# The second head pair's queries copied by ScalarE, one weight chunk loaded later, and GpSimd's power moved ahead of the bias split

## The chip, the cores and the metric

One core of a Trainium2 chip runs the whole kernel in one launch. The metric is the device time of one execution in microseconds (us); before the change it is 155.54 us, the median of 3 runs (155.25 to 155.56).

The engines are named as in the profile: PE is TensorE (PEld its weight loads), DVE is VectorE, ACT is ScalarE, POOL is GpSimd, SP is the sync engine, which here issues nearly all DMAs. Each engine runs its own instruction stream in order, and waits only where its stream has a wait on a semaphore.

## The reference, cut to what matters

The input is 512 rows of 128 features and a 512 x 512 adjacency matrix. Two layers of two blocks each update the rows, each block behind a layer norm:

```
x = x + gnn0(layernorm(x), adj)   # 8 heads of 16: softmax(q k / 4, masked by adj) v, then Wo, bo
x = x + ffn0(layernorm(x))        # H = gelu(x W1 + b1); softmax gate; one of 8 experts: p_e (H Wd[e] + bd[e])
x = x + gnn1(layernorm(x), adj)   # cosine attention over the same adjacency
x = x + ffn1(layernorm(x))        # top 2 of 8 experts, each gelu(x W1[e] + b1[e]) W2[e] + b2[e]
```

The change touches the first attention (`gnn0`), the step from it to `ffn0`, and the loading and splitting of the weights `Wd` of `ffn0`.

## The kernel before, in words

**Number format.** Most matmuls are made of products of rounded operands: a value is split in a high part (a rounded copy) and a low part (the rest), and high x high, high x low and low x high are summed. "Splitting" a weight chunk (`split`, L445) is one POOL instruction for the high part (L450) and two for the low part (L453, L454). A chunk is 128 x 512, 256 KB. Chunks 0 to 7 are `Wd`; the others are the experts' weights of the last block. SP loads them in groups (`LOADS`, L61) with a semaphore for a group, and a split waits for its whole group.

**Attention scores.** The 8 heads are handled as 4 pairs p = 0 to 3, the 512 query rows as two halves hf = 0 and 1. That makes 8 steps k = 4 hf + p of 4 units each, 32 units n. For each unit PE computes a score tile of 128 query rows by 512 keys (`score_a`, L1346; rows `ps<-k_st,q_st 96x512`), and DVE adds the mask and takes the row maximum in one instruction (`row_max`, L926). Two PSUM banks alternate, so `score_a(n)` waits for row maximum n - 2. After the 4 units of a step DVE writes the negated maxima (`negate_max`, L936), PE transposes them (`negmax_rows`, L1371), ACT copies them into the queries as extra rows (`max_into_queries`, L597), and PE computes the scores a second time, transposed, with mask and maximum in the same sum (`score_b`; rows `maskT<-identb` and `q_st<-k_st`), whose exponentials ACT takes (`exponentials`, L606). PE's stream is woven by hand: one `score_a` of the next step, then one quarter of `score_b` of this one.

**Stacking.** `score_a` multiplies three stacked blocks of 32 rows: queries [high, high, low] against keys [high, low, high]. For heads 0 and 1 the stacked form comes straight from the projection. For the others the projection is made once for all heads (`project_hi` on ACT gives `proj_hi`, which is tile `h_hi`; `low_part` on DVE gives `proj_lo`, which is tile `h_lo`), and DMAs inside SBUF move each head's rows into the blocks of `k_st` and `q_st` (`stack`, L328). Keys take 3 DMAs for a head, queries 3 for a pair. SP issues most of them, one after another (L382 to L396); ACT issues three: block 0 of head 3's keys, and the two high blocks of pair 1's queries. Pair 1 is first needed by `score_a(4)`. `first_ones(2)` and `(3)` (ACT, L589) write the row that picks the maximum for heads 2 and 3.

**Weights.** SP issues chunks 0 and 1 ahead of the stacking DMAs (`FRONT_CHUNKS`), chunks 2 and 3 behind them, then `late_sb` (988.5 KB: Wo, W1, gate weights), chunks 4 to 7, the biases `bd` (into tile `part`), and chunks 8 to 12. POOL splits chunks 0 to 7 in a row from 23.5 us on, then W1, and then makes `xbo` = x + bo (L509), which DVE's `first_rows(0)` (L958) needs.

**From attention to ffn0.** For the first two row tiles DVE adds the projection to `xbo` (L958), takes statistics (L875, L884) and writes the variance into `base` (L887). POOL raises it to the power -1/2 (`power("ln2a")`, L442) and DVE scales the rows (L894). PE transposes them (`rows_back(0)`, L1456), ACT and DVE make the high and low part, and PE computes the hidden layer (`first_hidden(0)`). `hidden_first` on ACT (L627) applies Gelu into tile `part`. The biases lie in the same tile, so ACT waits for `bd_made` before its first Gelu; `bd_made` is signalled by POOL's low part of the biases (L514), for which ACT wrote the high part earlier (L693). POOL's order here is: W1, `xbo`, biases' low part, gate weights (L518, L519), `power("ln2a")`, wait for the scaled rows, gate weights of the last block (L523, L524), splits of chunks 8 to 13, `power("ln2b")` for the other two tiles, splits of 14 to 20.

Of the kernel before, what the change touches and what calls it, by code (L numbers as in the profile page):

```python
# [56 lines left out]
WD_CHUNKS = 2 * KT  # L57
SLOTS = 12
EARLY_CHUNKS = SLOTS + 1
FRONT_CHUNKS = 2  # L60
LOADS = [(0, 2), (2, 4), (4, 6), (6, 8), (8, 10), (10, 12), (12, 13), (13, 15), (15, 17), (17, 19), (19, 21), (21, 24)]  # L61
LOAD_OF = {c: i for i, (a, b) in enumerate(LOADS) for c in range(a, b)}


# [38 lines left out]
def build(nc, x, adj, early, late, rows, ones, bd, chunks, out):  # L103
# [16 lines left out]
    with ExitStack() as ctx:  # L120
# [143 lines left out]
        def tok(t):  # L264
# [5 lines left out]

        names = """ld_x ld_base ld_all ld_keys ld_wv ld_late ld_rows ld_ones ones_made ones_first st_out mask_made msg_made identb_made
            sel_made ln1 ln2 ln4 fr pr_mm pr_hi pr_lo v_mm v_made v_biased xT1_tr xT1 mt_tr mt_made sa
            rowmax negm_made nm_tr nm_in sb_mm exp1 pv1 o_copied o_tr o_normed at_tr at_copied op_mm x1_made
            xT2_tr xT2_lo xT2 h0_mm h0_act h0_hi h0_lo lg0_mm lg0_shift lg0_act gate0 gm2 combined
            f_tr f_copied kq_mm q_copied kq_ss kq_max kq_root kq_normed kq_tr
            kq_copied at2_mm exp2 pv2 x3_made xT4_tr xT4_hi xT4_lo y_half h_mm h_act h_hi_s h_hi_a
# [62 lines left out]
        def stack_keys_hi(eng, h, blocks=(0, 2)):  # L339

            eng.wait_ge(S["pr_hi"], PROJ_NO["k"] + 1)
            for b in blocks:
                stack(eng, key_rows(h, b), proj_hi[h * DH:(h + 1) * DH, 0, :], keys_stacked(h))
# [12 lines left out]
        def stack_queries_lo(eng, p):  # L356
            eng.wait_ge(S["pr_lo"], PROJ_NO["q"] + 1)
            stack(eng, q_st[2 * BLOCK:3 * BLOCK, p, :], proj_lo[p * BLOCK:(p + 1) * BLOCK, 1, :], stacked[2 * p])

        @block.sync  # L360
        def _(sp):
            sp.dma_start(x_sb[:, :, :], x.rearrange("p (t d) -> p t d", t=T)).then_inc(S["ld_x"], 16)
            c = early_cols("e1", "wk0")
            sp.dma_start(early_sb[:, c], early[:, c]).then_inc(S["ld_keys"], 16)
            c = early_cols("ident", "wq0")
            sp.dma_start(early_sb[:, c], early[:, c]).then_inc(S["ld_base"], 16)
            adj_t = adj.rearrange("(t p) n -> t p n", p=P)
            sp.dma_start(adj_sb[:, 0, :], adj_t[0]).then_inc(ld_adj[0], 16)
            c = early_cols("wk", "fb1")
            sp.dma_start(early_sb[:, c], early[:, c]).then_inc(S["ld_all"], 16)  # L370
            c = early_cols("wv", "wv")
            sp.dma_start(early_sb[:, c], early[:, c]).then_inc(S["ld_wv"], 16)
            for t in range(1, T):
                sp.dma_start(adj_sb[:, t, :], adj_t[t]).then_inc(ld_adj[t], 16)
            b = slice(3 * BLOCK, 4 * BLOCK)
            staged_ones = big[b, H:2 * H - 4, :]
            sp.dma_start(staged_ones, ones.rearrange("p (h n) -> p h n", h=H - 4)).then_inc(S["ld_ones"], 16)
            sp.dma_start(rows_sb[:, :], rows.partition_broadcast(P)).then_inc(S["ld_rows"], 16)
            for c in range(FRONT_CHUNKS):
                load_chunk(sp, c)  # L380

            sp.wait_ge(S["zeroed_k"], 1)  # L382
            stack_keys_hi(sp, 2)
            stack_keys_lo(sp, 2)
            stack_queries_lo(sp, 1)
            stack_keys_hi(sp, 3, (2,))
            stack_keys_lo(sp, 3)
            stack_queries_hi(sp, 2)
            stack_queries_lo(sp, 2)
            sp.wait_ge(S["ld_ones"], 16)  # L390
            stack(sp, k_st[b, 4:H, :], staged_ones, S["ones_made"])
            stack_queries_hi(sp, 3)
            stack_queries_lo(sp, 3)
            stack_keys_hi(sp, 7)
            stack_keys_lo(sp, 7)
            for c in range(FRONT_CHUNKS, 4):  # L396
                load_chunk(sp, c)
            sp.dma_start(late_sb[:, :], late).then_inc(S["ld_late"], 16)
            for c in range(4, 8):
                load_chunk(sp, c)  # L400
            sp.dma_start(bd_sb, bd.partition_broadcast(2 * BLOCK)).then_inc(S["ld_bd"], 16)
            for c in range(8, SLOTS):
                load_chunk(sp, c)

            sp.wait_ge(S["mask_made"], T)
            load_chunk(sp, SLOTS)
            sp.wait_ge(S["ld_late"], 16)
            sp.dma_start(sel[:, :, :].rearrange("p e m -> p (e m)").bitcast(F32), l_("sel")).then_inc(S["sel_made"], 16)

            sp.wait_ge(S["sb_mm"], STEPS * 2)  # L410
            for c in range(EARLY_CHUNKS, 19):
                load_chunk(sp, c)
            sp.wait_ge(S["pv1"], 4)
            for c in range(19, N_CHUNKS):
                load_chunk(sp, c)
            sp.wait_ge(S["out_made"], 1)
            store(sp, 0)

        @block.gpsimd
        def _(pool):  # L420
# [82 lines left out]
            for c in range(WD_CHUNKS):  # L503
# [4 lines left out]
            nc.gpsimd.tensor_tensor(w1_lo, l_("w1"), w1_hi, ALU.subtract).then_inc(S["w1_made"], 1)  # L508
            nc.gpsimd.tensor_tensor(xbo[:, :, :], x_sb[:, :, :], r_("bo").unsqueeze(1).to_broadcast([P, T, D]),  # L509
                                    ALU.add).then_inc(S["xbo_made"], 1)  # L510
            low = slice(BLOCK, 2 * BLOCK)
            pool.wait_ge(S["bd_hi"], 1)
            pool.wait_ge(S["xbo_made"], 1)
            nc.gpsimd.tensor_tensor(bd_st[low, :], bd_sb[low, :], bd_st[low, :], ALU.subtract)\  # L514
                .then_inc(S["bd_made"], 1)
            pool.wait_ge(S["bd_made"], 1)
            wg = l_("wg0").rearrange("p (k e) -> p k e", k=KT)
            then(nc.gpsimd.tensor_scalar(wg_st[:, :, 0:E], wg, 1.0, 0.0, ALU.mult, ALU.add))  # L518
            nc.gpsimd.tensor_tensor(wg_st[:, :, E:2 * E], wg, wg_st[:, :, 0:E], ALU.subtract)\  # L519
                .then_inc(S["wg_made"], 1)  # L520
            power("ln2a")
            pool.wait_ge(S["ln2"], 2)
            then(nc.gpsimd.tensor_scalar(wg1_st[:, 0:E], l_("wg1"), 1.0, 0.0, ALU.mult, ALU.add))  # L523
            nc.gpsimd.tensor_tensor(wg1_st[:, E:2 * E], l_("wg1"), wg1_st[:, 0:E], ALU.subtract)\  # L524
                .then_inc(S["wg1_made"], 1)
            for c in range(WD_CHUNKS, 14):
                split(c)
            power("ln2b")
            pool.wait_ge(S["ln2"], 4)
            for c in range(14, 21):  # L530
                split(c)
            power("f0")
            split(21)
# [28 lines left out]
        def _(act):  # L562
# [19 lines left out]
            def mask_copy(hf, n=slice(0, T)):  # L582
                act.wait_ge(S["mt_tr"], hf + 1)
                nc.scalar.copy(maskT[:, n, half_cols(hf)], ps[:, MT_BANKS[hf], :].bitcast(BF16)
                               .rearrange("p (n q) -> p n q", n=T)[:, n, :]).then_inc(S["mt_made"], 1)

            def first_ones(h):
                b = slice(3 * BLOCK, 4 * BLOCK)
# [68 lines left out]
            turned(1)  # L657
            project_hi("k", proj_hi[:, 0, :], e_("bk"))
            act.wait_ge(S["zeroed_k"], 1)
            stack_keys_hi(act, 3, (0,))  # L660
            project_hi("q", proj_hi[:, 1, :], e_("bq"))
            project_hi("q0b", q_st[:, 0, half_cols(1)], e_("bq0"), half_cols(1))
            stack_queries_hi(act, 1)
            values_copy(0)
            first_ones(2)
            mask_copy(0)
            max_into_queries(0)
            values_copy(1)
            first_ones(3)
            exponentials(0)  # L670
            max_into_queries(1)
            exponentials(1)
            exponentials(2)
# [3 lines left out]
            for k in range(2, STEPS):  # L677
                if k == 5:
                    outputs_copy(0, 1)
                if k == 6:  # L680
                    attended_copy(0)
                    act.wait_ge(S["wkq_mm"], 1)
                    nc.scalar.copy(l_("wkq"), ps[:, 7, 2 * P:4 * P]).then_inc(S["wkq_made"], 1)
                if k == 2:
                    mask_copy(1, slice(2, T))
                exponentials(2 * k)
                if k + 1 < STEPS:
                    max_into_queries(k + 1)
                if k == 3:
                    outputs_copy(0, 0)  # L690
                if k == 4:
                    act.wait_ge(S["ld_bd"], 16)
                    nc.scalar.copy(bd_st[0:2 * BLOCK, :], bd_sb).then_inc(S["bd_hi"], 1)  # L693
                exponentials(2 * k + 1)
            rows_high(0)

            act.wait_ge(S["warmed"], 1)
# [605 lines left out]
        def _(pe):  # L1303
# [42 lines left out]
            def score_a(n):  # L1346

                hf, p, t, a = a_unit(n)
                if p == 0:
                    pe.wait_ge(S["pr_lo"], PROJ_NO["q0b" if hf else "q0a"] + 1)  # L1350
                elif hf == 0 and n % 2 == 0:

                    h = 2 * p + a
                    pe.wait_ge(keys_stacked(h), 16 * STACK_DMAS)
                    if a == 0:
                        pe.wait_ge(stacked[h], 16 * (STACK_DMAS if h in POOL_HEADS else 2 * STACK_DMAS))
                if n >= 2:
                    pe.wait_ge(S["rowmax"], n - 1)
                b = slice(0, 3 * BLOCK)
                mm(ps[:, n % 2, :], q_st[b, p, tok(t)], k_st[b, 2 * p + a, :]).then_inc(S["sa"], 1)  # L1360
# [118 lines left out]
            score_a(3)  # L1479
            mask_back(0)  # L1480
            values(1)
            negmax_rows(0)
            score_a(4)
            score_a(5)
            for i in range(4):
                score_b(0, i)
# [467 lines left out]
```

## Time and profile before

| | value |
|---|---|
| median of the runs | 155.54 us |
| profiled execution, its own time | 155.69 us |
| its span | 153.9 us |
| outside the span | 1.79 us |
| PE busy | 145.8 us, 95% |
| DVE, ACT, POOL busy | 116.0, 97.5, 89.2 us |
| granted clock of PE | full in all 40 slices |
| DMA | 12.61 MB, mostly in slices 0 to 15; slice 6 (23.1 to 26.9 us) moves 348 GB/s |

The span runs from the first to the last instruction of the profiled execution; the 1.79 us outside it are start and end. All times quoted from the trace are counted from the span's start. Because a busy PE includes the pipelined ends of matmuls, the places where PE stood still are read from the idle times in brackets of the timeline and from the distance between starts.

### The profile page before, as it was taken

What the parts mean: (1) busy time and instruction counts of PE and PEld (TensorE: products, weight loads), DVE (VectorE), ACT (ScalarE), POOL (GpSimd) and SP (SyncE); (2) the same over time, 40 slices, a digit from 0 to 9 for tenths busy, and PEclk for the clock granted to TensorE, in tenths of its full rate; (3) what the DMA queues carried; (4) which work ended last, traced back from release to release, by engine and by line L of the source; (5) the groups of instructions that cost most, each with busy time, mean ns of one, the idle gap of its engine ahead of it and who ended that gap; (6) DMA issues with size and microseconds to landing.
All of it is one profiled execution on the core that took longest, in us unless ns stands there. A gap on an engine that the chain in (4) does not pass through costs nothing.

```text
span 153.9 us, 2682 instructions
## 1 busy us (share of the span) xinstructions
PE 145.8 (95%) x854; PEld 109.6 (71%) x854; DVE 116.0 (75%) x330; ACT 97.5 (63%) x196; POOL 89.2 (58%) x126
## 2 busy tenths in 40 slices
PE   7898899999998999999999999989999999999991
PEld 2246576556685678887778988577888888888890
DVE  3779799768564279759989962627998999998973
ACT  3267669358589885279434367659894876876900
POOL 8879999969997999699578370530000033213030
PEclk9999999999999999999999999999999999999999
DMA  4997749996001965000000000000000000000002
GB/s 168 331 266 199 159 94 348 340 273 242 11 0 34 296 215 211 0 0 0 6 0 0 0 0 4 0 0 0 0 2 6 0 0 0 0 0 0 4 0 68
DMA packets 6925, 12.61 MB, mean 82 GB/s; under 512 B 1088, under 2 KB 1984, under 8 KB 6848
## 3 DMA queue, kind: packets, MB, share of 16 engines
q1 hardware_dynamic: 6224, 11.86, 24.9%
q0 software_dynamic: 288, 0.30, 0.9%
q10 hardware_dynamic: 400, 0.30, 0.7%
q8 instruction: 7, 0.11, 0.3%
q14 instruction: 6, 0.05, 0.1%
HBM read 10.22 MB, written 0.26 MB: 68 GB/s over the span
## 4 chain that ended last, share of the span: by engine, by line
PE 59%; POOL 11%; DMA 8%; DVE 7%; SPq 6%; ACT 3%; issue 3%; POOLq 1%; DVEq 0%; ACTq 0%
PE ps L1305 57%; DMA w_raw<-in_chunks 6%; SPq L328 5%; POOL w_lo L453 2%; POOL w_lo L454 2%; DMA x_sb<-in_x 2%; POOL w_hi L450 2%; POOL root L442 2%; POOL bd_st L514 2%; ACT big L829 1%; SPq L316 1%; DVE w_hi L1210 1%; DVE xn L894 1%; POOLq L120 1%; POOL w_adj L508 1%
## 5 line engine op out<-in xcount | busy, mean ns | idle before, releaser
L476 POOL TENSOR_TENSOR o_sb<-o_sb,part 128x512 f32<-128x512 f32 x5 | 6.9, 1382 | 39.4 <-DVE part L1251 33.3
L926 DVE CUSTOM_DVE_ANT_0 ps<-ps,mask 128x512 f32<-128x512 f32 x32 | 22.1, 702 | 5.3 <-PE ps L1305 5.1
L829 ACT ACTIVATE big<-ps,early_sb 128x512 f32<-128x512 f32 x32 | 20.7, 682 | 7.1 <-PE ps L1305 7.1
L606 ACT ACTIVATE big<-ps 128x1024 f32<-128x1024 f32 x16 | 16.4, 1026 | 6.6 <-PE ps L1305 6.3
L1305 PE MATMUL ps<-q_st,k_st 128*128 128x256 f32 x64 | 18.3, 374 | 0.0
L1305 PE MATMUL ps<-k_st,q_st 96*128 96x512 f32 x32 | 14.2, 455 | 1.7 <-DVE mx L926 1.1
L1305 PE MATMUL ps<-maskT,identb 128*128 128x512 bf16 (+3 forms) x42 | 15.0, 357 | 0.0
L1305 PE MATMUL ps<-w_hi,h_hi 128*128 128x512 f32 (+1 forms) x36 | 14.1, 391 | 0.0
L1210 DVE TENSOR_TENSOR h_lo<-big,h_hi 128x512 fp32r<-128x512 f32 x16 | 12.6, 811 | 1.2 <-ACT h_hi L837 0.9
L1305 PE MATMUL ps<-w_lo,h_hi 128*128 128x512 f32 (+1 forms) x36 | 13.2, 367 | 0.0
L1305 PEld LDWEIGHTS ps<-q_st,k_st 128*128 128x128 f32 x64 | 12.5, 195 | 0.8
L1210 DVE TENSOR_TENSOR w_hi<-big,w_hi 128x512 fp32r<-128x512 f32 x16 | 12.4, 811 | 0.5 <-ACT w_hi L837 0.3
L1073 DVE SCALAR_TENSOR_TENSOR x<-ps,gate,x 128x128 f32<-128x128 f32 x32 | 11.2, 350 | 1.0
L1305 PE MATMUL ps<-w_hi,h_lo 128*128 128x512 f32 (+1 forms) x36 | 11.9, 372 | 0.0
L442 POOL TENSOR_TENSOR root<-base,minus_half 128x1 f32<-128x1 f32 (+2 forms) x10 | 6.5, 658 | 8.3 <-DVE base L1178 5.3
L453 POOL TENSOR_TENSOR w_lo<-w_raw,w_hi 128x256 fp32r<-128x256 f32 x12 | 8.8, 737 | 1.0
L1305 PEld LDWEIGHTS ps<-k_st,q_st 96*128 96x128 f32 x32 | 5.9, 188 | 4.6 <-issue 2.0
L454 POOL TENSOR_TENSOR w_lo<-w_raw,w_hi 128x256 fp32r<-128x256 f32 x12 | 9.2, 763 | 0.0
L450 POOL TENSOR_SCALAR w_hi<-w_raw 128x512 fp32r<-128x512 f32 x12 | 7.6, 631 | 1.2 <-DMA w_raw<-in_chunks 1.2
L1305 PE MATMUL ps<-big,v_sb 128*32 128x256 f32 x128 | 7.9, 383 | 0.0
L485 POOL TENSOR_SCALAR mask<-adj_sb 128x512 bf16<-128x512 int32 x4 | 7.7, 1929 | 0.3
L1305 PEld LDWEIGHTS ps<-maskT,identb 128*128 128x128 bf16 x42 | 4.1, 98 | 5.0 <-issue 3.1
(267 smaller groups left out, 406.7 us busy)
## 6 DMA issues: line engine op xcount, KB each, us to landing
w_raw<-in_chunks SPq DMA_DIRECT2D x12, 256.0 KB, 6.9
adj_sb<-in_adj SPq DMA_DIRECT2D x4, 256.0 KB, 4.9
k_raw<-in_chunks SPq DMA_DIRECT2D x4, 256.0 KB, 3.2
big<-in_chunks SPq DMA_DIRECT2D x4, 256.0 KB, 3.1
late_sb<-in_late SPq DMA_DIRECT2D x1, 988.5 KB, 8.0
sel<-late_sb SPq DMA_DIRECT2D x1, 512.0 KB, 9.7
q_raw<-in_chunks SPq DMA_DIRECT2D x2, 256.0 KB, 4.6
early_sb<-in_early SPq DMA_DIRECT2D x1, 387.0 KB, 3.2
```

The lines of the kernel that those rows point to most:

```text
L328: eng.dma_start(dst.bitcast(F32), src.bitcast(F32)).then_inc(done, 16)
L442: nc.gpsimd.tensor_tensor(root[:, a:b], base[:, a:b], minus_half[:, 0:b - a], ALU.pow)\
L450: then(nc.gpsimd.tensor_scalar(hi, raw, 1.0, 0.0, ALU.mult, ALU.add))
L453: nc.gpsimd.tensor_tensor(lo[:, half_cols(0)], raw[:, half_cols(0)], hi[:, half_cols(0)], ALU.subtract)
L454: nc.gpsimd.tensor_tensor(lo[:, half_cols(1)], raw[:, half_cols(1)], hi[:, half_cols(1)], ALU.subtract)\
L485: nc.gpsimd.tensor_scalar(mask[:, t, :], adj_sb[:, t, :], 0.0, MASKED, ALU.is_equal, ALU.mult)\
L606: nc.scalar.activation(big[:, 2 * h:2 * h + 2, :], ps[:, b:b + 2, :], ACT.Exp, scale=DH ** -0.5)\
L829: nc.scalar.activation(whole[:, c, :], ps[:, (c + 1) % 4, :], ACT.Gelu, bias=e_("fb1", i, E * KT)).then_inc(S["h_act"], 1)
L926: nc.vector.tensor_tensor_reduce(out=ps[:, n % 2, :], in0=ps[:, n % 2, :], in1=mask[:, t, :], scale=1.0, scalar=-3e38, op0=ALU.add, op1=AL ...
L1073: return nc.vector.scalar_tensor_tensor(out=x2[:, t, :], in0=ps[:, bank, i * D:(i + 1) * D], scalar=gate[:, t, e:e + 1], in1=(x1 if e == 0 ...
L1210: nc.vector.tensor_tensor(low[:, c, :], whole[:, c, :], high[:, c, :], ALU.subtract)\
L1305: return nc.tensor.matmul(out_, lhsT, rhs, start=start, stop=stop, skip_group_check=True)
```

## The change

Six edits, in four groups.

Queries of pair 1: SP's DMA for the low block and ACT's two DMAs for the high blocks are gone. ACT copies the rows itself with `second_queries`, 32 x 256 elements an instruction: three copies for the first half of the query rows around `project_hi("q0b")`, three for the second half behind `exponentials(5)`. `score_a(4)` waits for three of them, `score_a(20)` for six.

Keys: ACT issues block 0 of head 2 where it issued block 0 of head 3; SP issues the rest, so head 3 has all three DMAs on SP.

Order on ACT and PE: `first_ones(2)` goes behind `values_copy(1)`, `first_ones(3)` behind `exponentials(0)`; `score_a(4)` goes ahead of `negmax_rows(0)`.

Weights and POOL: chunk 1 is loaded behind the stacking DMAs, in one group with chunks 2 and 3. The biases' low part goes behind `power("ln2a")` and the wait for the scaled rows, and chunk 13 is split behind `power("ln2b")`.

```diff
-FRONT_CHUNKS = 2
-LOADS = [(0, 2), (2, 4), (4, 6), ...
+FRONT_CHUNKS = 1
+LOADS = [(0, 1), (1, 4), (4, 6), ...
@@ sync
-            stack_keys_hi(sp, 2)
+            stack_keys_hi(sp, 2, (2,))
             stack_keys_lo(sp, 2)
-            stack_queries_lo(sp, 1)
-            stack_keys_hi(sp, 3, (2,))
+            stack_keys_hi(sp, 3)
             stack_keys_lo(sp, 3)
@@ gpsimd, behind xbo
-            low = slice(BLOCK, 2 * BLOCK)
-            pool.wait_ge(S["bd_hi"], 1)
             pool.wait_ge(S["xbo_made"], 1)
-            nc.gpsimd.tensor_tensor(bd_st[low, :], bd_sb[low, :], bd_st[low, :], ALU.subtract)\
-                .then_inc(S["bd_made"], 1)
-            pool.wait_ge(S["bd_made"], 1)
             wg = l_("wg0").rearrange("p (k e) -> p k e", k=KT)
...
             power("ln2a")
             pool.wait_ge(S["ln2"], 2)
+            low = slice(BLOCK, 2 * BLOCK)
+            pool.wait_ge(S["bd_hi"], 1)
+            nc.gpsimd.tensor_tensor(bd_st[low, :], bd_sb[low, :], bd_st[low, :], ALU.subtract)\
+                .then_inc(S["bd_made"], 1)
+            pool.wait_ge(S["bd_made"], 1)
...
-            for c in range(WD_CHUNKS, 14):
+            for c in range(WD_CHUNKS, 13):
                 split(c)
             power("ln2b")
             pool.wait_ge(S["ln2"], 4)
-            for c in range(14, 21):
+            for c in range(13, 21):
                 split(c)
@@ scalar
+            def second_queries(hf, blocks):
+                src = slice(BLOCK, 2 * BLOCK)
+                for b in blocks:
+                    if b == 2:
+                        act.wait_ge(S["pr_lo"], PROJ_NO["q"] + 1)
+                    else:
+                        act.wait_ge(S["pr_hi"], PROJ_NO["q"] + 1)
+                    part_ = proj_lo if b == 2 else proj_hi
+                    nc.scalar.copy(q_st[b * BLOCK:(b + 1) * BLOCK, 1, half_cols(hf)], part_[src, 1, half_cols(hf)])\
+                        .then_inc(S["q1_made"], 1)
...
-            stack_keys_hi(act, 3, (0,))
+            stack_keys_hi(act, 2, (0,))
             project_hi("q", proj_hi[:, 1, :], e_("bq"))
+            second_queries(0, (0, 1))
             project_hi("q0b", q_st[:, 0, half_cols(1)], e_("bq0"), half_cols(1))
-            stack_queries_hi(act, 1)
+            second_queries(0, (2,))
             values_copy(0)
-            first_ones(2)
             mask_copy(0)
             max_into_queries(0)
             values_copy(1)
+            first_ones(2)
+            exponentials(0)
             first_ones(3)
-            exponentials(0)
...
                 exponentials(2 * k + 1)
+                if k == 2:
+                    second_queries(1, (0, 1, 2))
@@ tensor, score_a
-                    if a == 0:
+                    if a == 0 and p == 1:
+                        pe.wait_ge(S["q1_made"], 3)
+                    elif a == 0:
                         pe.wait_ge(stacked[h], 16 * (STACK_DMAS if h in POOL_HEADS else 2 * STACK_DMAS))
+                elif p == 1 and n % 4 == 0:
+                    pe.wait_ge(S["q1_made"], 6)
@@ tensor, order
             values(1)
+            score_a(4)
             negmax_rows(0)
-            score_a(4)
             score_a(5)
```

## Rows read from the trace of the kernel before

**Rows 1.** The page, chain that ended last: share of the span by engine.
```profile
PE 59%; POOL 11%; DMA 8%; DVE 7%; SPq 6%; ACT 3%; issue 3%; POOLq 1%; DVEq 0%; ACTq 0%
```

**Rows 2.** Stretches: length, busy us (instructions) by engine, granted clock, DMA share, GB/s.
```profile
66.00:98.00 32.00, 32.00 (x196) 26.66 (x195) 24.53 (x91) 18.99 (x63) 19.98 (x31) 1.00 0.00 1
```

**Rows 3.** PE's timeline, 15 to 67 us: start, us, instruction [idle before <-releaser].
```profile
15.47 0.38 PE L1371 MATMUL ps<-early_sb,negm 128*128 128x128 f32 x2
16.28 0.70 PE L1305 MATMUL ps<-k_st,q_st 96*128 96x512 f32 x2 [0.43 <-DMA q_st<-h_lo]
...
17.74 0.47 PE L1305 MATMUL ps<-k_st,q_st 96*128 96x512 f32 x1 [0.29 <-DVE mx L926]
...
20.39 0.61 PE L1341 MATMUL ps<-identb,mask 128*128 128x128 bf16 x8
...
29.88 0.50 PE L1305 MATMUL ps<-k_st,q_st 96*128 96x512 f32 x1
...
49.01 0.58 PE L1456 MATMUL ps<-early_sb,xn 128*128 128x128 f32 x2 [0.49 <-DVE xn L894]
49.52 1.93 PE L1305 MATMUL ps<-big,v_sb 128*32 128x256 f32 x32
...
66.02 0.38 PE L1456 MATMUL ps<-early_sb,xn 128*128 128x128 f32 x2
```

**Rows 4.** DVE's timeline, 16 to 50 us.
```profile
16.79 0.70 DVE L926 CUSTOM_DVE_ANT_0 ps<-ps,mask 128x512 f32<-128x512 f32 x1 [0.96 <-PE ps L1305]
...
45.68 0.42 DVE L958 TENSOR_TENSOR x<-ps,xbo 128x256 f32<-128x256 f32 x1 [1.32 <-PE ps L1305]
...
46.95 0.25 DVE L887 TENSOR_SCALAR base<-mv 128x2 f32<-128x2 f32 x1
...
48.61 0.60 DVE L894 TENSOR_SCALAR xn<-x,mv,root 128x128 f32<-128x128 f32 x2 [1.34 <-POOL root L442]
```

**Rows 5.** POOL's timeline, 16 to 63 us.
```profile
16.08 3.93 POOL L485 TENSOR_SCALAR mask<-adj_sb 128x512 bf16<-128x512 int32 x2
...
25.57 0.62 POOL L450 TENSOR_SCALAR w_hi<-w_raw 128x512 fp32r<-128x512 f32 x1
...
33.09 0.62 POOL L450 TENSOR_SCALAR w_hi<-w_raw 128x512 fp32r<-128x512 f32 x1 [1.21 <-DMA w_raw<-in_chunks]
...
43.40 1.27 POOL L509 TENSOR_TENSOR xbo<-x_sb,rows_sb 128x512 f32<-128x512 f32 x1
44.81 2.35 POOL L514 TENSOR_TENSOR bd_st<-part,bd_st 32x1024 fp32r<-32x1024 f32 x1
...
47.76 0.74 POOL L442 TENSOR_TENSOR root<-base,minus_half 128x2 f32<-128x2 f32 x1
...
49.76 0.62 POOL L450 TENSOR_SCALAR w_hi<-w_raw 128x512 fp32r<-128x512 f32 x1
...
60.93 0.77 POOL L453 TENSOR_TENSOR k_st<-k_raw,k_st 128x256 fp32r<-128x256 f32 x1
```

**Rows 6.** ACT's timeline, 13 to 53 us.
```profile
13.41 0.58 ACT L579 COPY v_sb<-ps 128x512 f32<-128x512 f32 x1 [0.84 <-PE ps L1305]
14.02 0.61 ACT L589 CAST k_st<-early_sb 32x512 fp32r<-32x512 f32 x1
...
15.89 0.36 ACT L597 CAST q_st<-ps 32x256 fp32r<-32x256 f32 x1
...
27.58 1.02 ACT L606 ACTIVATE big<-ps 128x1024 f32<-128x1024 f32 x1 [0.34 <-PE ps L1305]
...
52.11 0.48 ACT L627 ACTIVATE part<-ps,early_sb 128x256 f32<-128x256 f32 x1 [0.59 <-PE ps L1305]
```

**Rows 7.** SP's timeline at 13 us: issue of the pair's low queries.
```profile
13.03 0.63 SPq L328 DMA_DIRECT2D q_st<-h_lo  x1
```

**Rows 8.** Chunks issued at 21.4 and 22.0 us: time from issue to landing.
```profile
DMA to landing us min/median/max: 3.0/3.8/4.5
```

**Rows 9.** The chain in order of time, from chunk 5's issue: start, us, what.
```profile
23.47 9.54 DMA w_raw<-in_chunks
```

More of the change, by code:

```diff
@@ L59 @@
 EARLY_CHUNKS = SLOTS + 1
-FRONT_CHUNKS = 2
-LOADS = [(0, 2), (2, 4), (4, 6), (6, 8), (8, 10), (10, 12), (12, 13), (13, 15), (15, 17), (17, 19), (19, 21), (21, 24)]
+FRONT_CHUNKS = 1
+LOADS = [(0, 1), (1, 4), (4, 6), (6, 8), (8, 10), (10, 12), (12, 13), (13, 15), (15, 17), (17, 19), (19, 21), (21, 24)]
 LOAD_OF = {c: i for i, (a, b) in enumerate(LOADS) for c in range(a, b)}
@@ L272, in build @@
             sel_made ln1 ln2 ln4 fr pr_mm pr_hi pr_lo v_mm v_made v_biased xT1_tr xT1 mt_tr mt_made sa
-            rowmax negm_made nm_tr nm_in sb_mm exp1 pv1 o_copied o_tr o_normed at_tr at_copied op_mm x1_made
+            rowmax negm_made nm_tr nm_in sb_mm exp1 pv1 q1_made o_copied o_tr o_normed at_tr at_copied op_mm x1_made
             xT2_tr xT2_lo xT2 h0_mm h0_act h0_hi h0_lo lg0_mm lg0_shift lg0_act gate0 gm2 combined
```

## The prediction

> **What bounds the kernel now.** I read three views in this order. First the chain that ended last, by engine [rows 1]: PE holds 59% of it, POOL 11%. POOL is off the path in a kernel bound by PE alone, so there is a stretch where POOL's stream decides. Second the stretches: from 66 to 98 us PE is busy for all of its 32.00 us at the full clock and DMA moves almost nothing [rows 2]. So what PE gains before 66 us arrives at 98 us and goes on to the end, since nothing there is tied to a clock time. Third the timelines, for places where PE stands still although it has work. Two of them concern this change:
>
> - At 16.28 us PE starts `score_a(4)` after 0.43 us idle, released by the DMA that brings the low queries of pair 1 [rows 3]. SP issued it at 13.03 us [rows 7], so it landed some 3.2 us after its issue. DVE had nothing to do for 0.96 us before row maximum 4 at 16.79 [rows 4].
> - At 49.01 us PE starts `rows_back(0)` after 0.49 us idle, released by DVE's scaled rows, which began at 48.61 after 1.34 us idle for POOL's power [rows 3, 4]. The power started at 47.76 [rows 5], but its input was ready at 46.95 + 0.25 = 47.20 [rows 4]. POOL spent 44.81 to 47.16 on the biases' low part [rows 5]: the power was queued behind it.
>
> **Queries of pair 1 by ACT.** Removed: one DMA on SP (0.63 us of its stream [rows 7]), two on ACT. Added on ACT: three copies of 32 x 256 before `values_copy(0)`. The trace has this shape from PSUM at 0.36 us, and a 32 x 512 copy from SBUF at 0.61 us [rows 6]; from SBUF at 256 columns I take 0.36, with 0.61 as the upper end. ACT's two DMA issues took about as long as three copies, so `values_copy(0)` stays near 13.41 [rows 6]. The last copy needs the low part that DVE finishes at about 13.0, so three copies are done by 13.7, or 14.6 at 0.61 each. Head 2's keys now come from two queues; SP reaches their low block at 11.6 instead of 12.4, and with the 3.2 us landing of above they are there by 14.8. Both are in time for `score_a(4)` at 15.47, the slot that `negmax_rows(0)` leaves it [rows 3]. Head 3 has three DMAs on SP, but SP has one issue less ahead of its last, so it is about 0.6 us earlier too.
>
> What is late next: `negmax_rows(0)` moves from 15.47 to about 15.75, so ACT's copy of the maxima (15.89 now [rows 6]) to 16.17, and the first `score_b` to 16.6, only 0.3 us earlier. Row maximum 4 however starts at 15.98 instead of 16.79, which removes PE's 0.29 us wait for it at 17.74 [rows 3], and PE is 0.7 us ahead from there. At `mask_back(1)`, 20.39 us [rows 3], that becomes 19.69. There PE meets something the change doesn't move: POOL's masks of tiles 2 and 3 end at 16.08 + 3.93 = 20.01 [rows 5]. So PE goes on at 20.06, and the gain of the front is 20.39 - 20.06 = 0.33 us. Its bounds are 0 (DVE's row maxima set the pace again) and 0.7 (the masks come earlier).
>
> The second three copies stand behind `exponentials(5)`, which ends at 27.58 + 1.02 = 28.60 [rows 6]. `score_a(20)` wants them at 29.88 [rows 3]. Started 0.27 us apart, as overlapping copies of 0.36 are, they end at 29.5: hidden, with 0.35 us to spare. With no overlap and 0.61 each they end at 30.6 and cost 0.75. The Trainium skill ("ScalarE: Activation LUTs", section "What ACT_TABLE_LOAD costs") prices an instruction with immediate scale and bias at 186 ns plus 0.833 ns an element with 93 ns of overlap back to back; by that the three are an estimated 1.0 us and also end in time. No row here shows that operation from SBUF at 256 columns.
>
> `first_ones` (0.61 us [rows 6]) moves into ACT's waits ahead of and behind `exponentials(0)`: nothing.
>
> **The power ahead of the biases.** POOL now goes from `xbo` over the gate weights (0.55 us) to the power. `xbo` ends at 43.40 + 1.27 = 44.67 [rows 5], so POOL is ready at 45.2 and waits for its input at 47.20 - 0.33 = 46.87. The power starts at 46.93 instead of 47.76: 0.83 to 0.88 us earlier, of which 0.33 is the front's. DVE scales at 47.73, PE transposes at 48.13. PE ends its last `score_b` at about 48.0, so its 0.49 us idle disappears and the gain on PE is 49.01 - 48.13 = **0.88 us**. PE then has 1.93 us of `weighted_values` [rows 3], which covers ACT's and DVE's work on the transposed rows.
>
> The biases' low part starts when both rows are scaled, 48.61 + 0.60 - 0.88 = 48.33, so at 48.42, and is done at 50.8 with its 2.35 us [rows 5]. ACT's first Gelu wants it: 52.11 now [rows 6], 51.23 then. Its cover is the table load and its first use (to 52.11 - 0.59 = 51.52 now, 51.19 then). Slack 0.4 us; every us beyond it costs one.
>
> POOL's splits of chunks 8 to 12 start at 51.3 instead of 49.76 and end at 51.3 + (60.93 - 49.76) = 62.5 [rows 5]. `power("ln2b")` comes then, 0.6 us after its input, and the second tiles are scaled by 63.9. PE wants them at 66.02 - 0.88 = 65.1 [rows 3]: hidden. Chunk 13 is needed in the last block only.
>
> **Chunk 1 later.** It leaves a front where nothing waited for it. The group of chunks 1 to 3 now has to be there at POOL's second split, 25.57 us; before, chunks 2 and 3 were wanted two us later. They were issued at 21.4 and 22.0 and landed 3.0 and 4.5 us later [rows 8], the last at 26.5. SP reaches them 0.6 us earlier, but has 256 KB more: at the 348 GB/s that the page shows for slice 6 that is 0.75 us. So the group lands between 26.6 and 27.3; I take 26.9. POOL idles 1.3 us, then needs 33.09 - 1.21 - 25.57 = 6.31 us for three splits and reaches chunk 4 at 33.2. It idled until 33.09 there anyway, for chunk 5's landing 9.54 us after issue [rows 5, 9], which I expect up to 0.7 us later. POOL is then 0.1 to 0.7 us late with `xbo`. DVE wants `xbo` at 45.68 - 0.33 = 45.35 [rows 4] and it ends at 44.67: slack 0.68. Hidden, but narrowly.
>
> **Sum.** -0.33 (queries) - 0.55 (power) + 0 (chunk 1) + 0 (biases) = -0.88 us. From the profiled execution, 153.9 + 1.79 = 155.69, that gives 154.81; it was 0.15 us above the median, so the median becomes 154.66, about **154.7 us**.
>
> **Rivals.**
>
> - *A: only one of the two gains arrives.* The row maxima have one DVE instruction of 0.70 us a unit against PE's 0.70 us a unit, so DVE could swallow the front's lead: then 155.54 - 0.55 = 155.0. Or the power is held by `xbo`: then 155.2. For it: both engines are near their limit in the score stage. Against it: DVE starts earlier as well.
> - *B: new waits take both.* The copies cost their upper end and `score_a(20)` waits 0.75 us: 155.54 - 0.88 + 0.75 = 155.4. For it: ACT is in order and the copies sit ahead of `exponentials(6)`. Against it: the 0.36 us row [rows 6], and the overlap of copies back to back.
> - *C: the late chunk group makes it slower.* Place: POOL's second split. In the busy stretch a chunk took up to 9.54 us to land [rows 9]; so issued at 21.9, the group could land as late as 31.4. Everything behind it on POOL, `xbo` above all, shifts. It decides from a landing later than 27.4 (slack gone), and the total becomes slower than before by over 0.3 us from 28.6 on. With the middle of 26.7 and 31.4, 29.0, chunk 4 is split at 35.4, 2.3 us late: 2.3 - 0.68 - 0.88 = +0.7, so 156.3; the extreme is 158.7. The Trainium skill ("DMA: Bandwidth & Descriptors", section "Issuing engines are not separate DMA queues") says that all issued transfers run on the same 16 engines and interleave; by that rule the 988.5 KB and the chunks issued behind the group take their share before it has landed, as chunk 3's 4.5 us against chunk 2's 3.0 shows [rows 8].
> - *D: the change to the queries doesn't do what it says*, since head 2's keys land late after all. At 3.2 us landing they have 0.7 us to spare; otherwise as A, 155.0.
>
> **How the numbers follow.** Forecast 0.47; A and D 0.23; B 0.15; C 0.15. Less than 0.2% (0.31 us) can't be told from no change in a measurement of this kernel. Forecast, A and D are faster by more than that: 0.70. B is the same: 0.15. C is slower: 0.15. The range takes in the front's upper bound (155.54 - 0.7 - 0.55 = 154.3), A, B, and the near edge of C: 154.2 to 155.7. The forecast's own range is 154.3 to 154.9.
>
> **What would show it.** In the changed trace: `score_a(4)` at about 15.5 with no DMA ahead of it; PE idle up to 20.06 before `mask_back(1)`; three copies ending before 29.6 and `score_a(20)` without a wait; POOL idle about 1.3 us before the second split, and little or none before chunk 4; L958 released by PE, not POOL; POOL's power at 46.9 released by DVE; no PE idle at 48.1; the first Gelu released by PE. Wrong would be: L958 released by POOL (C), the Gelu released by L514, or PE's start of `rows_back(0)` later than 48.5.

## The result and the profile after

The changed kernel is slower: 157.49 us as the median of 20 runs, against 155.48 for the kernel before in 20 runs beside it; the ratio is 1.0076, 95% interval 1.0048 to 1.0105. I had forecast 154.7 us. The ratio leaves out the eight runs near 159 us, in which the granted clock of PE was lower (0.989 on average), and the two longest of the kernel before (157.44 and 158.66); the medians of all runs differ by 1.3%. The times of the changed kernel fall in three groups: six at 155.5 to 156.0, six at 157.3 to 157.7, eight at 158.8 to 159.0. The profiled execution is one of the middle group: 157.74 us, span 155.9.

The places that the prediction named come first. PE's timeline after (columns as in [rows 3]):

```profile
15.31 0.58 PE L1319 MATMUL ps<-k_st,q_st 96*128 96x512 f32 x1
...
20.14 0.61 PE L1355 MATMUL ps<-identb,mask 128*128 128x128 bf16 x8 [0.38 <-issue]
...
29.69 0.50 PE L1319 MATMUL ps<-k_st,q_st 96*128 96x512 f32 x1
...
48.57 0.58 PE L1474 MATMUL ps<-early_sb,xn 128*128 128x128 f32 x2 [0.27 <-DVE xn L908]
...
75.96 0.74 PE L1319 MATMUL ps<-w_hi,h_lo 128*128 128x512 f32 x2 [2.43 <-DVE h_lo L989]
```

`score_a(4)` no longer waits for a DMA; `mask_back(1)` comes at 20.14 instead of 20.39 behind 0.38 us idle; `score_a(20)` has no wait; `rows_back(0)` starts at 48.57 against 49.01 [rows 3], 0.44 us ahead where 0.88 was forecast. Up to there the change is a gain. Then PE stands still for 2.43 us at 73.5 to 75.96, in a stretch that had been busy for all of its 32.00 us [rows 2]. These two numbers are the whole difference of the two spans: 153.9 - 0.44 + 2.43 = 155.89, measured 155.9.

ACT's timeline after, the copies of pair 1's queries and the first Gelu:

```profile
12.25 0.83 ACT L595 CAST q_st<-h_hi 32x256 fp32r<-32x256 f32 x2
...
28.38 0.83 ACT L595 CAST q_st<-h_hi 32x256 fp32r<-32x256 f32 x2
29.24 0.40 ACT L595 CAST q_st<-h_lo 32x256 fp32r<-32x256 f32 x1
...
51.67 0.48 ACT L638 ACTIVATE part<-ps,early_sb 128x256 f32<-128x256 f32 x1 [0.53 <-PE ps L1319]
```

Three copies took 1.26 us from first start to last end and ended at 29.64, before `score_a(20)` at 29.69: hidden by 0.05 us only. The Gelu was released by PE, not by the biases.

POOL's timeline after, and the landing of the three chunks that were issued at 21.1 to 22.2 us (view as [rows 8]):

```profile
27.91 0.62 POOL L449 TENSOR_SCALAR w_hi<-w_raw 128x512 fp32r<-128x512 f32 x1 [2.28 <-DMA w_raw<-in_chunks]
...
44.45 1.27 POOL L508 TENSOR_TENSOR xbo<-x_sb,rows_sb 128x512 f32<-128x512 f32 x1
...
47.33 0.73 POOL L441 TENSOR_TENSOR root<-base,minus_half 128x2 f32<-128x2 f32 x1 [0.98 <-DVE base L901]
48.85 2.37 POOL L519 TENSOR_TENSOR bd_st<-part,bd_st 32x1024 fp32r<-32x1024 f32 x1 [0.79 <-DVE xn L908]
...
72.14 0.75 POOL L453 TENSOR_TENSOR q_st<-q_raw,q_st 128x256 fp32r<-128x256 f32 x1
72.84 0.74 POOL L452 TENSOR_TENSOR w_big<-big,w_big 128x256 fp32r<-128x256 f32 x1
73.54 0.72 POOL L453 TENSOR_TENSOR w_big<-big,w_big 128x256 fp32r<-128x256 f32 x1
74.22 0.72 POOL L452 TENSOR_TENSOR w_big<-big,w_big 128x256 fp32r<-128x256 f32 x1
74.90 0.72 POOL L453 TENSOR_TENSOR w_big<-big,w_big 128x256 fp32r<-128x256 f32 x1
77.59 0.55 POOL L441 TENSOR_TENSOR root<-base,minus_half 128x1 f32<-128x1 f32 x1 [1.97 <-DVE base L901]
```

```profile
DMA to landing us min/median/max: 2.6/3.3/5.6
```

The last chunk of the group was issued at 22.2 and landed 5.6 us later, at 27.8. POOL waited 2.28 us for it, and `xbo` ended at 45.72. DVE's timeline after shows what that did, and what held PE later:

```profile
45.82 0.42 DVE L972 TENSOR_TENSOR x<-ps,xbo 128x256 f32<-128x256 f32 x1 [1.67 <-POOL xbo L508]
...
69.46 3.05 DVE L1087 SCALAR_TENSOR_TENSOR x<-ps,gate,x 128x128 f32<-128x128 f32 x8
72.55 4.36 DVE L989 TENSOR_TENSOR h_lo<-part,h_hi 128x256 fp32r<-128x256 f32 x4
```

The addition to `xbo` is now released by POOL; the power follows at 47.33. The last row is the loss: the four low parts of the second half's hidden layer took 4.36 us. The instructions of tile `h_lo` from 72 to 76.8 us (duration in ns, least / median / most; then who waited):

```profile
L989 DVE TENSOR_TENSOR h_lo<-part,h_hi x4: 410/410/3355, 72.5 to 76.5; 128x256 fp32r<-128x256 f32 x4
...
  PEld ps L1319: 2.9, 1
  PE ps L1319: 2.4, 1
```

Three of the four took 0.41 us. The first took 3.36 us, from 72.55 to about 75.9, and POOL's last split ended at 74.90 + 0.72 = 75.62. So DVE's subtraction, with two operands in SBUF, got nowhere while POOL ran its subtractions, also with two SBUF operands, one behind the other. POOL's own took 0.72 to 0.75 us, undisturbed. DVE's `x<-ps,gate,x` just before, whose tensor operands are one in PSUM and one in SBUF, ran beside the same POOL stream at its usual 0.38 us each.

In the kernel before the same four stood at (DVE's timeline of the kernel before):

```profile
73.07 2.15 DVE L975 TENSOR_TENSOR h_lo<-part,h_hi 128x256 fp32r<-128x256 f32 x4
```

POOL's last split instruction there, in POOL's timeline of the kernel before:

```profile
73.35 0.92 POOL L454 TENSOR_TENSOR w_big<-big,w_big 128x256 fp32r<-128x256 f32 x1
```

So POOL's run ended at 74.27. The change brought DVE there 0.52 us earlier and let POOL's run end 1.35 us later: the overlap grew from 1.2 to 3.1 us.

The Trainium skill ("SBUF — State Buffer", section "Who interferes with whom") says that a DVE instruction with two SBUF inputs contends with a GpSimd instruction that reads SBUF; the Trainium skill ("SBUF — State Buffer", section "Summary: rules for kernel authors") also says that the second of the two to issue is blocked until the first finishes. By that rule the first low part would have waited out one POOL instruction, an estimated 0.75 us at most by POOL's rows. The trace agrees that they contend, but the wait here went over more than four POOL instructions; the measurement decides.

### The profile page after: what moved, and what is told of

Its sections match the earlier page's. It is cut to its first block, busy times and chain, and to the rows that moved or that the text cites. A ratio compares the mean times of both kernels' runs of the same rounds, so it can differ in the third digit from the quotient of the medians.

```text
span 155.9 us, 2686 instructions
## 1 busy us (share of the span) xinstructions
PE 146.1 (94%) x854; PEld 109.8 (70%) x854; DVE 117.9 (76%) x330; ACT 99.9 (64%) x202; POOL 89.0 (57%) x126
## 4 chain that ended last, share of the span: by engine, by line
PE 53%; DVE 14%; POOL 13%; DMA 5%; issue 4%; ACT 4%; SPq 4%; POOLq 1%; DVEq 0%; ACTq 0%
PE ps L1319 51%; DMA w_raw<-in_chunks 4%; POOL w_lo L452 3%; SPq L328 3%; POOL w_lo L453 3%; POOL w_hi L449 3%; DVE h_lo L989 2%; DVE x L1087 2%; DMA x_sb<-in_x 2%; POOL root L441 2%; DVE ps L940 1%; ACT big L843 1%; DVE w_hi L1224 1%; DVE xn L908 1%; POOLq L120 1%
## 5 line engine op out<-in xcount | busy, mean ns | idle before, releaser
L989 DVE TENSOR_TENSOR h_lo<-part,h_hi 128x256 fp32r<-128x256 f32 x8 | 7.4, 951 | 3.6 <-ACT h_hi L641 3.6
L1319 PEld LDWEIGHTS ps<-w_hi,h_lo 128*128 128x128 f32 x36 | 6.6, 188 | 3.9 <-DVE h_lo L989 2.9
```

The costliest lines, as they stand in the source:

```text
L989: nc.vector.tensor_tensor(h_lo[:, c, half_cols(hf)], hidden0[:, c, :], h_hi[:, c, half_cols(hf)], ALU.subtract).then_inc(S["h0_lo"], 1)
L1319: return nc.tensor.matmul(out_, lhsT, rhs, start=start, stop=stop, skip_group_check=True)
```

## The experiments

Theory T: POOL's uninterrupted run of splits holds DVE's low parts, and the change lengthened the overlap. Rivals: R1, the late chunk group costs the time; R2, POOL's lateness does, since the last block wants its weights; R3, the loss needs the biases' low part behind the power.

**e1: POOL steps aside.** The changed kernel with

```diff
-            for c in range(13, 21):
+            for c in range(13, 19):
+                split(c)
+            pool.wait_ge(S["h0_lo"], 2 * KT)
+            for c in range(19, 21):
                 split(c)
```

> The changed kernel, with POOL waiting, ahead of the split of chunk 19, until DVE has written all low parts of the second half's hidden layer (L989, h_lo). Theory T: in the changed kernel DVE's first of these four instructions took 3.36 us because POOL's splits, which also read two SBUF operands, ran on without a gap until 75.6 us, and PE stood still for 2.43 us. With POOL's stream interrupted the four take together 1.7 to 2.2 us, PE's idle time before h_lo falls from 2.43 us to under 0.3, and what was ahead at 49 us (48.57 against 49.01, 0.44 us) reaches the end: 0.3 to 0.5 us faster than the kernel before, 155.0 to 155.2. Rival R1 (the chunk group that lands late is the cause): nothing changes, about 157.5. Rival R2 (POOL's stream being late is itself the cause, for the split weights of the last block): slower still, since POOL now loses another 1 to 2 us.

Measured: 155.07 us, kernel before beside it 155.65; ratio 0.9954 (0.9925 to 0.9982); the six runs lie between 154.6 and 155.4. DVE's timeline of e1:

```profile
71.79 1.62 DVE L992 TENSOR_TENSOR h_lo<-part,h_hi 128x256 fp32r<-128x256 f32 x4
```

The four low parts take 1.62 us (1.7 to 2.2 were expected) and PE has no idle time there. One wait turns the loss into a gain. R1 and R2 fall: the chunk load is untouched, and POOL's remaining splits are even later relative to DVE's work.

**e2 and e4: parts of POOL's order alone, on the kernel before.** e2 moves only chunk 13 behind the second power (`range(WD_CHUNKS, 13)`, `range(13, 21)`); e4 takes all of POOL's new order.

> The kernel before, with one edit: chunk 13 is split behind the power for the second tiles and not ahead of it, so eight splits and not seven stand behind that power without a gap. Queries, chunk loads and the biases' low part are as before. Theory T: POOL's uninterrupted run then ends at 64.30 + 8 x 1.40 = 75.5 us instead of 74.27, and DVE reaches its low parts at 73.07: the first of the four is held until about 75.5, PE stands still for 1 to 2 us, and the kernel is 1.0 to 2.0 us slower (156.5 to 157.5) in most executions. Rival R1 (late chunk group): no difference, 155.5. Rival R3 (the loss needs the biases' low part behind the power): no difference.

> The kernel before with POOL's new order alone (biases' low part behind the power, chunk 13 behind the second power); queries and chunk loads as before. Theory T: the power starts 0.5 us earlier, rows_back(0) too, and then DVE is held at its low parts as in the changed kernel: POOL's run ends at about 75.6, PE idle 2 to 2.5 us, total 1 to 2 us slower than before (156.5 to 157.5). Rival R1 (late chunk group): 0.5 us faster, 155.0.

Measured: e2 156.89 us against 155.65, ratio 1.0070 (1.0032 to 1.0108). e4 155.94 against 155.65, ratio 1.0013 (0.9984 to 1.0042). Both profiles show neither the 1.6 us of e1 nor the 4.4 us of the changed kernel, but a third pattern. DVE, POOL and PE of e2:

```profile
73.15 3.25 DVE L975 TENSOR_TENSOR h_lo<-part,h_hi 128x256 fp32r<-128x256 f32 x4
```

```profile
73.42 0.93 POOL L454 TENSOR_TENSOR w_big<-big,w_big 128x256 fp32r<-128x256 f32 x1
74.33 0.92 POOL L453 TENSOR_TENSOR w_big<-big,w_big 128x256 fp32r<-128x256 f32 x1
75.20 0.92 POOL L454 TENSOR_TENSOR w_big<-big,w_big 128x256 fp32r<-128x256 f32 x1
```

```profile
80.03 0.33 PE L1614 MATMUL ps<-early_sb,x 128*128 128x128 f32 x1 [1.03 <-DVE x L1073]
```

The two engines alternate: while both run, DVE takes up to 0.96 us an instruction instead of 0.41, POOL 0.92 instead of 0.73. The four take 3.25 us, and PE pays 1.03 us later, at the transposed rows behind them. In e4 the same (3.26 us, PE idle 0.95) eats the 0.6 us that the power gains (`rows_back(0)` at 48.40). So one chunk moved is enough for a loss, against R1 and R3. e2's time was as expected, but not by the mechanism expected: no low part was held until 75.5 us in its profile. e4 was expected slower by 1 to 2 us and missed that: its profiled execution (156.12) alternated, and four others took 155.8 to 156.0; the sixth took 158.83, at a granted clock of 0.989.

**e3: the queries alone.**

> The kernel before with the edits to the second pair's queries, head 2's and 3's keys, first_ones and score_a(4) alone; chunk loads and POOL's order as before. Both theories: PE reaches mask_back(1) 0.25 to 0.35 us earlier. The power for the first tiles stays queued behind the biases' low part at 47.7 to 47.8, so rows_back(0) stays at 49.0 and the gain of the front is given back there: within 0.2 us of the kernel before (155.3 to 155.6). If instead the front's gain reaches the end, 155.2.

Measured: 155.51 against 155.65, ratio 0.9974 (0.9941 to 1.0006): unclear. The six runs are two at 154.7 to 154.8 and four at 155.5 to 155.8. In the profiled execution (154.71) POOL never waited for a chunk behind the first split: `xbo` began at 41.92 instead of 43.40 and the power was released by DVE at 46.77, although the biases' low part still stood ahead of it. The queue at the power, which was expected to give the front's gain back, was not there; it depends on when the chunks land in an execution.

**e5, e6: chunk 1 at the front again.** e5 is the changed kernel with `FRONT_CHUNKS = 2` and the old `LOADS`; e6 is e5 with e1's wait.

> The changed kernel with chunk 1 loaded at the front again, as before the change. Theory T (POOL's uninterrupted splits hold DVE's low parts): POOL idles 1.2 us less at its second split and reaches xbo about 1 us earlier, the addition to xbo (L972) is released by PE, and rows_back(0) comes 0.3 to 0.5 us earlier than in the changed kernel (48.1 to 48.3); the loss behind 70 us stays, so the time stays above the kernel before: 155.4 to 157.2 depending on whether the two engines alternate or DVE is held for the whole run. Rival R1 (late chunk group): back at 154.7 to 155.0.

> The changed kernel with chunk 1 at the front again and with POOL's wait for the low parts ahead of the split of chunk 19. Theory T: both gains of the prediction arrive, 0.33 at the masks and 0.4 to 0.55 at the power: 154.6 to 154.9, and 0.1 to 0.4 us better than e1, where xbo was late. Under R2 (POOL late is the cause) it is no better than e5.

Measured: e5 157.40 us (at most 157.2 was expected), ratio 1.0137 (1.0086 to 1.0187). e6 154.95 us in 12 runs between 154.56 and 155.02, kernel before 155.69, ratio 0.9957 (0.9931 to 0.9983). Without the late group e5's power starts at 46.91, as forecast, and `rows_back(0)` at 48.15, yet e5 is as slow as the changed kernel: R1 falls a second time. POOL's and PE's timelines of e6:

```profile
46.93 0.73 POOL L441 TENSOR_TENSOR root<-base,minus_half 128x2 f32<-128x2 f32 x1 [2.89 <-DVE base L904]
```

```profile
48.18 0.58 PE L1477 MATMUL ps<-early_sb,xn 128*128 128x128 f32 x2
```

The forecast for these was 46.93 and 48.13, and e6's span is 153.1, 0.8 under the profiled kernel before: this is the kernel that the prediction described. It gains 0.74 us on the kernel before beside it, where 0.88 was forecast. It was expected 0.1 to 0.4 us better than e1, which loads chunk 1 late, and is not: against their own kernels before the two have the same ratio. In e1's profiled execution the late group had landed early enough, and `rows_back(0)` came at 47.81.

e5's profile also shows what the standstill costs on top. Stretches of e5 (columns as in [rows 2]):

```profile
73.00:74.00 1.00, 0.08 (x1) 0.00 (x0) 1.00 (x1) 0.45 (x2) 1.00 (x3) 1.00 0.03 8
74.00:75.00 1.00, 0.00 (x0) 0.00 (x0) 1.00 (x1) 0.00 (x0) 1.00 (x2) 1.00 0.00 0
75.00:76.00 1.00, 0.46 (x1) 0.46 (x2) 1.00 (x3) 0.00 (x0) 0.21 (x1) 0.65 0.00 0
76.00:77.00 1.00, 1.00 (x4) 0.70 (x4) 0.93 (x5) 0.00 (x0) 0.00 (x0) 0.50 0.00 0
77.00:80.00 3.00, 3.00 (x13) 2.41 (x13) 2.75 (x9) 0.34 (x2) 2.82 (x5) 0.71 0.00 0
```

The same view, in short stretches around the two changes of the clock:

```profile
75.30:75.40 0.10, 0.00 (x0) 0.00 (x0) 0.10 (x1) 0.00 (x0) 0.00 (x0) 0.50 0.00 0
78.60:78.80 0.20, 0.20 (x2) 0.19 (x1) 0.20 (x1) 0.00 (x0) 0.20 (x1) 0.72 0.00 0
78.80:79.00 0.20, 0.20 (x2) 0.17 (x1) 0.17 (x2) 0.00 (x0) 0.20 (x1) 1.00 0.00 0
```

PE stands still from 73.1 to 75.5. At 75.3, still idle, its granted clock falls to 0.50, the lower of its two levels (1.2 of 2.4 GHz), and it is back at 1.00 before 78.8. This execution has a span of 157.0; those of e5 without it have about 155.5. e5's two runs at 158.8 and 159.0 and the changed kernel's eight near 159 all have a mean granted clock of 0.989, as this one; I take them for the same case.

**e7: a longer run.** The changed kernel with `power("f0")` behind the splits of chunks 21 and 22.

> The changed kernel with the power f0 behind the splits of chunks 21 and 22 and not ahead of them, so that POOL's uninterrupted run is ten splits and ends at about 78.4 us instead of 75.6. The power itself is not wanted by DVE before 87 us. Theory T: where DVE is held, the first low part now takes up to 6 us and PE stands still for about 5 us, so executions near 160 us appear; where the engines alternate, all four low parts and what follows on POOL take longer only by the alternation, and the time is as in the changed kernel. Without the holding (any other cause) the move costs nothing: 157.5.

Measured: two runs at 155.9, four at 161.4 to 162.9; median 161.95. The profiled execution is one of the two (low parts 3.25 us in all, alternating), so the standstill of the others was not seen in a trace. But with an instruction moved by two splits, four of six executions are 5.5 to 7.0 us longer than the other two, where those of the changed kernel were 1.2 to 3.5 us longer. That the time held grows with the length of POOL's run, as T says, is read from these times.

e7's profile is also the counterpart to e5's, which was held. DVE and POOL of e5, then of e7:

```profile
72.13 4.36 DVE L989 TENSOR_TENSOR h_lo<-part,h_hi 128x256 fp32r<-128x256 f32 x4
71.72 0.76 POOL L453 TENSOR_TENSOR q_st<-q_raw,q_st 128x256 fp32r<-128x256 f32 x1
72.42 0.75 POOL L452 TENSOR_TENSOR w_big<-big,w_big 128x256 fp32r<-128x256 f32 x1
```

```profile
72.13 3.25 DVE L989 TENSOR_TENSOR h_lo<-part,h_hi 128x256 fp32r<-128x256 f32 x4
71.71 0.76 POOL L453 TENSOR_TENSOR q_st<-q_raw,q_st 128x256 fp32r<-128x256 f32 x1
72.41 0.94 POOL L452 TENSOR_TENSOR w_big<-big,w_big 128x256 fp32r<-128x256 f32 x1
```

DVE arrives at the same point of POOL's instruction, to 0.01 us, and is held in one and not in the other. So the point of arrival, as finely as the trace tells it, does not decide between the two.

e7's front is that of the changed kernel, with the late chunk group. Its POOL and PE there:

```profile
26.81 0.62 POOL L449 TENSOR_SCALAR w_hi<-w_raw 128x512 fp32r<-128x512 f32 x1 [1.27 <-DMA w_raw<-in_chunks]
```

```profile
48.13 0.59 PE L1474 MATMUL ps<-early_sb,xn 128*128 128x128 f32 x2
```

Here the group lands as forecast, POOL idles 1.27 us and `rows_back(0)` comes at 48.13.

**e8: masks later.** e6 with `mask_back(1)` woven behind the first quarter of step 1.

> As e6, with mask_back(1) moved on PE from behind negmax_rows(1) to behind the first quarter of score_b of step 1, so that PE does not stand still for POOL's masks. Its result is wanted only by the second half's scores. Expected: PE's 0.35 us idle ahead of mask_back(1) goes, and the kernel is 0.2 to 0.4 us faster than e6 (154.2 to 154.6), unless DVE's row maxima swallow it, then as e6.

Measured: 154.94 us, the same as e6 (154.95); the gain of 0.2 to 0.4 us did not come. PE's timeline of e8:

```profile
19.98 0.47 PE L1322 MATMUL ps<-k_st,q_st 96*128 96x512 f32 x1 [0.26 <-DVE mx L943]
...
20.76 0.62 PE L1358 MATMUL ps<-identb,mask 128*128 128x128 bf16 x8
```

PE's wait for the masks becomes a wait for DVE's row maximum: the front's gain of 0.2 to 0.3 us is bounded there by DVE too.

**e9: the kernel before with POOL stepping aside.**

> The kernel before with POOL's wait for the low parts ahead of the split of chunk 19, nothing else. Theory T: the kernel before has a small share of the same loss, since its run of splits ended at 74.27 us, 1.2 us behind DVE's arrival at 73.07: its times on this chip reach from 154.8 to 157.3 us. With the wait the upper end goes: no execution above 156.0, median 0 to 0.4 us lower than the kernel before. If the spread of the kernel before comes only from elsewhere (landing of chunks), it stays.

Measured: 155.09 us against 155.14, ratio 1.0013 (0.9980 to 1.0045), with three of twelve runs above 156.0, up to 157.45; none was expected. The low parts fell to 1.43 us, but neither median nor spread moved. So the kernel before lost nothing measurable here.

Up to 70 us e9 is the kernel before, and its profiled execution (154.90 us, span 153.1) shows part of what spreads the times:

```profile
32.32 0.62 POOL L450 TENSOR_SCALAR w_hi<-w_raw 128x512 fp32r<-128x512 f32 x1 [0.49 <-DMA w_raw<-in_chunks]
```

```profile
48.23 0.59 PE L1459 MATMUL ps<-early_sb,xn 128*128 128x128 f32 x2
```

POOL waited 0.49 us for the chunk, where it waited 1.21 in the profiled kernel before [rows 5], and `rows_back(0)` starts at 48.23 without idle time, 0.78 us ahead of [rows 3] and within 0.05 us of e6. The span, too, is e6's. So where the transfers land early, the order before the change loses next to nothing at the power: the 0.88 us that the prediction adds up was read from an execution in which they landed late. What the executions above 157 us are, in the kernel before as in e9, stays open.

**e10 and e11: one SBUF operand on either engine.** Both keep the changed kernel's order. In e10 POOL's instructions for chunks 18 to 20 are copies with one SBUF operand, in e11 DVE's four are; both kernels thus leave the low parts there uncomputed.

> The changed kernel in which POOL's two subtractions (two SBUF operands each, 0.73 us) for chunks 18, 19 and 20 are replaced by two copies of 512 columns (one SBUF operand each, about 0.61 us, one of them into an unused tile): the low parts of these chunks are therefore not computed. It asks whether POOL needs two operands to hold DVE. Theory T1 (a POOL instruction that reads SBUF at all holds DVE's second operand): DVE's first low part is still held, up to POOL's end at about 75 us, in part of the executions: 156.5 to 159. Theory T2 (only two operands on POOL hold it): the four low parts take 1.6 to 2.2 us and the time is 154.8 to 155.4.

> The changed kernel in which DVE's four low parts of the second half are copies (one SBUF operand) instead of subtractions (two SBUF operands): the low part is not computed there. POOL is as in the changed kernel. If DVE is held because it needs a second SBUF operand, the four instructions take at most 0.5 us each, PE does not stand still, and the time is 154.8 to 155.4 in all executions. If a copy of one SBUF operand is held as well, the first of them takes up to 3 us as before and the time is 157.5.

Measured: e10 155.84 us, ratio 1.0042 (1.0014 to 1.0071), eleven of twelve runs between 155.6 and 156.0; e11 155.38 us, ratio 1.0021 (0.9989 to 1.0052), eleven of twelve between 155.1 and 155.8; the kernel before beside them 155.14. DVE's timelines of e10 and of e11:

```profile
72.25 3.21 DVE L994 TENSOR_TENSOR h_lo<-part,h_hi 128x256 fp32r<-128x256 f32 x4
```

```profile
72.30 2.70 DVE L990 CAST h_lo<-part 128x256 fp32r<-128x256 f32 x4
```

Neither T1 nor T2 of e10 came out as written, and e11's four took more than the 0.5 us each that were expected of them if a single operand frees DVE. The engines still disturb each other: e10's four subtractions take 3.21 us against 1.43 with POOL still (e9), and e11's copies up to 0.83 us each, where DVE's copies of twice the columns at L1225 take 0.42 in the same execution. But the long hold, which 14 of the changed kernel's 20 runs show by their time, is gone but for at most one run in each. The changed kernel itself was not run beside these two, so the count is set against another session's. The Trainium skill ("SBUF — State Buffer", section "Who interferes with whom") lets a copy on DVE contend as well as a subtraction; e11's 2.70 us for four agree.

## Why the prediction was wrong

- *Queries by ACT, -0.33.* The mechanism was right: `score_a(4)` at 15.31, the masks as the next bound, PE 0.25 us ahead there. The copies took 0.40 us where I took 0.36, with starts 0.43 apart where I took 0.27, so the three took 1.26 us and not the 0.9 of the forecast or the estimated 1.0: they did not overlap. Hidden, but nearly not.
- *Chunk 1 later, 0.* I had the group land at 26.9. In the profiled execution it landed at 27.8, and the term was mis-sized: the slack of 0.68 us at `xbo` was overrun, the split of chunk 1 started 1.0 us later than forecast, L972 was released by POOL at 45.82, and the power came at 47.33 instead of 46.93. That is the 0.44 us missing at `rows_back(0)`. In the profiled execution of e7, with the same loads, the split started at 26.81 and `rows_back(0)` came at 48.13, as forecast. So the term is 0 or 0.44 us by the landing, and the forecast had one value for it.
- *Power ahead of the biases, -0.55.* The start was right: 46.93 in e6, 46.88 in e7. But the 0.55 us was read from one execution; in e9's the old order had almost nothing to gain there.
- *Splits of chunks 8 to 13 later, "hidden".* This is the step that failed. I asked only who waits for the splits' results and found nobody before 65 us. I did not ask what POOL's stream runs beside. Moved by 1.35 us it lay beside all four of DVE's low parts, whose results PE wants at once: +2.43 us in the profiled execution, about 1 us where the engines alternate, nearly 4 (2.4 + 1.5) where the clock falls too.
- *Rival C* named a slower outcome, and its first sign, L972 released by POOL, was there, but its price is the 0.44 us above and not the loss: with chunk 1 at the front e5 was as slow. That the measured 157.49 lies nearer to its 156.3 than to the forecast is luck. No rival held the cause that decided.

## What to carry to other kernels

When work on POOL moves in time, list what DVE does at the new place, not only who waits for POOL: two streams of two-operand SBUF instructions side by side can stop DVE for the rest of POOL's run. Put a wait into POOL's stream ahead of a DVE part that the critical engine wants; POOL here had the time to spare. And read a transfer's landing, and the wait that you mean to remove, in more than one execution: here both moved by 0.8 to 1.1 us between executions.

## What I had not expected of the hardware

- An instruction of 0.41 us on DVE took 3.36 us beside POOL's back-to-back subtractions, over more than four of them. The same pair of streams can also alternate, at 0.9 to 1.0 us each. What chooses between the two is open: e5 was held and e7 alternated with the same arrival to 0.01 us, and by their times one program does both (e7: 155.9 and 161.4 to 162.9).
- Two standstills of PE of nearly the same length, 2.47 us in e5 and 2.43 in the changed kernel: in the first the granted clock fell to its lower level 2.2 us in and stayed there for 3.4 us, in the second it stayed at 1.00. The difference is worth 1.5 us of span here.
